# Fp4 rounding split between VectorE and GpSimd, and local attention with pre-scaled rotation tables and folded squares

### What does this kernel compute?

```python
def fp4_quant_dequant(x):                 # blocks of 16 along the last dimension
    scale = jnp.maximum(jnp.max(jnp.abs(xb), -1, keepdims=True) / 6.0, 1e-12)
    xn = xb / scale
    idx = jnp.searchsorted(_MID, jnp.abs(xn))      # 7 thresholds, 8 magnitudes
    return (_GRID[idx] * jnp.sign(xn) * scale).reshape(shape)
fp4_linear = lambda x, w: einsum(fp4_quant_dequant(x), fp4_quant_dequant(w))
# sixth sublayer: fp4_linear(silu(fp4_linear(x, w_gate)) * fp4_linear(x, w_up), w_down)

def attn_layer(x, Wqkv, qs, ksc, Wo):     # eighth sublayer, 6 times, with an ffn_layer after each
    q, k, v = heads(x @ Wqkv)             # 16 heads of 64
    q = l2norm(q) * qs;  k = l2norm(k) * ksc
    q = q * cos * scale + rotate_half(q) * sin * scale
    k = k * cos / scale + rotate_half(k) * sin / scale
    return local_attention(q, k, v) @ Wo  # windows of 32, each sees itself and the one before
```

### Which lines change?

Fp4: the gates run two tiles ahead instead of one, the down product of a tile comes after the rounding of the next; the last three operations of each rounding of activations go to GpSimd; eight copies of transposed inputs go from VectorE to ScalarE. Local: the per-head scales are multiplied into the rotation tables on ScalarE once a quarter (the unscaled tables are loaded from DRAM each quarter), so that `rope` has three operations in place of four; GpSimd adds the two halves of the squares, so that `sums` has four matmuls in place of eight; the orders of work in the four engines' lists are changed.

```diff
 def round_fp4(core, e, tag, mag, sign, out, other, n, slot=None):
 ...
     ts(mag, mag, 5.0, 4.0, ALU.is_gt, ALU.mult).then_inc(*e.did())
+    if slot is not None:
+        ts(scale, scale, 0.5, None, ALU.mult).then_inc(*e.did(("levels",) + tag))
+        return
     chain()
     tt(out, out, mag, ALU.add).then_inc(*e.did())
     chain()
     stt(out, out, 0.5, sign, ALU.mult, ALU.mult).then_inc(*e.did())
     chain()
     tt(blocks(out), blocks(out), spread(scale), ALU.mult).then_inc(*e.did(tag))
+def scale_fp4(core, e, tag, mag, sign, out, n, slot):
+    tt, k = core.nc.gpsimd.tensor_tensor, n // QBLK
+    e.eng.wait_ge(*e.after("levels", *tag))
+    tt(out, out, mag, ALU.add).then_inc(*e.did())
+    e.eng.wait_ge(*e.last())
+    tt(out, out, sign, ALU.mult).then_inc(*e.did())
+    e.eng.wait_ge(*e.last())
+    tt(blocks(out), blocks(out), fp4_scale(core, slot, n).unsqueeze(2).broadcast_to([P, k, QBLK]),
+       ALU.mult).then_inc(*e.did(tag))
 ... fp4_tensor
-    up(0)
-    for g in range(TILES):
-        if g + 1 < TILES:
-            up(g + 1)
-        <down of g>
+    up(0)
+    up(1)
+    for g in range(TILES):
+        if g:
+            down(g - 1)
+        if g + 2 < TILES:
+            up(g + 2)
+    down(TILES - 1)
 ... fp4_vector
     gated(0)
+    gated(1)
     for g in range(TILES):
-        if g + 1 < TILES:
-            gated(g + 1)
         dve.wait_ge(*e.after("split", g))
         round_fp4(core, e, ("hq", g), ..., n, 4 + g % 2)
-        down(g)
+        if g:
+            down(g - 1)
+        if g + 2 < TILES:
+            gated(g + 2)
+    down(TILES - 1)
 ... LocalTensor.sums
-        pe.wait_ge(*e.after("squares", f, name, GROUPS - 1))
-        for n in range(2):
-            for g in range(GROUPS):
-                mm = matmul(bank[32 * g:32 * g + 32, 0:QTOK], spread, u["sq"][g][:, n * QTOK:(n + 1) * QTOK], start=n == 0, stop=n == 1)
+        pe.wait_ge(*e.after("folded_squares", f, name, GROUPS - 1))
+        for g in range(GROUPS):
+            mm = matmul(bank[32 * g:32 * g + 32, 0:QTOK], spread, u["sq"][g][:, 0:QTOK], start=True, stop=True)
 ... LocalScalar, four calls a quarter
+    def table(self, f, name, j):
+        for k in range(2):
+            c = k if j == 0 else 2 - 2 * k
+            ins = self.nc.scalar.activation(out[:, k * QTOK:(k + 1) * QTOK], base, ACT.Copy, scale=s[:, c:c + 1])
 ... LocalVector.rope
-        stt(part(0), x[0], s[:, 0:1], cos, ALU.mult, ALU.mult).then_inc(*e.did())
-        stt(part(1), x[1], s[:, 1:2], cos, ALU.mult, ALU.mult).then_inc(*e.did())
-        stt(part(2), x[1], s[:, 2:3], sin, ALU.mult, ALU.mult).then_inc(*e.did())
-        stt(part(3), x[0], s[:, 0:1], sin, ALU.mult, ALU.mult).then_inc(*e.did(("freed", f, name, g)))
+        tt(m[:, 0:2 * QTOK], bank, cos, ALU.mult).then_inc(*e.did())
+        tt(m[:, 2 * QTOK:3 * QTOK], bank[:, QTOK:2 * QTOK], sin[:, 0:QTOK], ALU.mult).then_inc(*e.did())
+        tt(m[:, 3 * QTOK:4 * QTOK], bank[:, 0:QTOK], sin[:, QTOK:2 * QTOK], ALU.mult).then_inc(
+            *e.did(("freed", f, name, g)))
 ... LocalPool, eight calls a quarter
+    def fold_squares(self, f, name, g):
+        self.pool.wait_ge(*e.after("squares", f, name, g))
+        self.nc.gpsimd.tensor_tensor(sq[:, 0:QTOK], sq[:, 0:QTOK], sq[:, QTOK:2 * QTOK], ALU.add).then_inc(
+            *e.did(("folded_squares", f, name, g)))
 ... local_pool
+            p.fold_squares(f, "K", 0..3)
             p.add(f, "K", 0..3)
+            p.fold_squares(f, "Q", 0..1)
             p.add(f, "Q", 0)
+            p.fold_squares(f, "Q", 2..3)
             p.add(f, "Q", 1..2)
             p.keep_last(f)
-            p.add(f, "Q", 3)
             p.scale(f, "K", 0..2)
+            p.add(f, "Q", 3)
             p.scale(f, "K", 3)
             p.scale(f, "Q", 0..3)
 ... local_vector
             v.rope(f, "K", 0)
-            v.normalise((f - 1) % QUARTERS, 1)
             v.rope(f, "K", 1)
             v.rope(f, "K", 2)
+            v.normalise((f - 1) % QUARTERS, 1)
+            v.guard(f, "K")
             v.rope(f, "K", 3)
```

More of the change, by code:

```diff
@@ L1222, with fp4_scale, round_fp4 @@
 SLOT = 2048
-def round_fp4(core, e, tag, mag, sign, out, other, n, weights_of_sign=True):
+def fp4_scale(core, slot, n):
+    return core.small[:, slot * P:slot * P + n // QBLK]
+def round_fp4(core, e, tag, mag, sign, out, other, n, slot=None):
     nc, sm = core.nc, core.small
@@ L1317, in up, with down @@
             core.product(e, core.to_dve, [(u["xq_t"][:, a:a + P], u["up_t"])], cols=HID)
-    up(0)
-    for g in range(TILES):
-        if g + 1 < TILES:
-            up(g + 1)
+    def down(g):
         pe.wait_ge(*e.after("hq", g))
@@ L1347, in fp4_scalar @@
         core.found.at[("fp4", "x_parts", t)] = core.found.at[("fp4", *label)]
+    for t in range(TILES):
+        bank, label = core.drain(e, core.to_act)
+        nc.scalar.activation(u["xq_t"][:, tok(t)], bank, ACT.Copy).then_inc(*e.did(label))
+        core.found.at[("fp4", "xq_t", t)] = core.found.at[("fp4", *label)]
     def silu(g):
@@ L1357, in silu, with split @@
             core.found.at[("fp4", "silu", g, j)] = core.found.at[("fp4", *label)]
-    silu(0)
-    for g in range(TILES):
-        if g + 1 < TILES:
-            silu(g + 1)
+    def split(g):
         act.wait_ge(*e.after("gated", g, 3))
@@ L1370, in fp4_scalar, with turn @@
             *e.did(("split", g)))
+    def turn(g):
         for k, (a, m) in enumerate(KC):
@@ L1376, in fp4_scalar @@
         core.found.at[("fp4", "h_t", g)] = core.found.at[("fp4", *label)]
+    silu(0)
+    silu(1)
+    split(0)
+    for g in range(TILES):
+        if g + 1 < TILES:
+            split(g + 1)
+        if g:
+            turn(g - 1)
+        if g + 2 < TILES:
+            silu(g + 2)
+    turn(TILES - 1)
     core.norm_act(e, "ln", u["y"], u["lnsq"], ("y",), "eps5")
@@ L1399, in fp4_vector @@
     core.found.at[("fp4", "wq_used")] = core.found.at[("fp4", *label)]
[L1400 to L1403, removed]
     def gated(g):
@@ L1424, in fp4_vector, with fp4_pool @@
         round_fp4(core, e, ("hq", g), u["mag"](g)[:, 0:n], u["sign"](g)[:, 0:n], u["q"](g)[:, 0:n],
-                  u["other"](g)[:, 0:n], n)
-        down(g)
-    core.norm_dve(e, "ln", u["y"], u["lnsq"], core.x, ("y",))
+                  u["other"](g)[:, 0:n], n, 4 + g % 2)
+        if g:
+            down(g - 1)
+        if g + 2 < TILES:
+            gated(g + 2)
+    down(TILES - 1)
+    core.norm_dve(e, "ln", u["y"], u["lnsq"], core.x, ("y",))
+    e.leave()
+def fp4_pool(core, e):
+    u, n = fp4_buffers(core), 4 * HID
+    core.begin(e, "fp4")
+    for g in range(4):
+        cut = slice(g * SEQ, (g + 1) * SEQ)
+        scale_fp4(core, e, ("xq", g), core.b[0][:, cut], core.b[1][:, cut], core.b[2][:, cut], SEQ, g)
+    for g in range(TILES):
+        scale_fp4(core, e, ("hq", g), u["mag"](g)[:, 0:n], u["sign"](g)[:, 0:n], u["q"](g)[:, 0:n], n, 4 + g % 2)
     e.leave()
@@ L1972, in local_shapes @@
               (("cos_q", cos * scale), ("sin_q", sin * scale), ("cos_k", cos * inv), ("sin_k", sin * inv))}
+    tables = {f"{n}_{q}": a[:, q * QTOK:(q + 1) * QTOK] for q in range(QUARTERS) for n, a in tables.items()}
     q, k = np.arange(P)[:, None], np.arange(2 * WIN)[None]
@@ L2041, in local_buffers @@
         vo=cut(b[3], 2048, 2048).rearrange("p (r c) -> p r c", r=4),
-        table=[cut(b[4], n * SEQ, SEQ) for n in range(4)],
+        table=[cut(b[4], n * 2048, 2048).rearrange("p (n j t) -> p n j t", n=2, j=2) for n in range(2)],
+        base=[cut(b[0], 3840, QTOK)] + [cut(core.small2, n * QTOK, QTOK) for n in range(2)] + [cut(even, 4608, QTOK)],
         prob=[cut(b[5], n * 1024, 1024).rearrange("p (c k) -> p c k", c=HEADS) for n in range(2)],
@@ L2071, in ffn_w, with base_in @@
     return core.wbuf[1][0:rows, at + a:at + (m if n is None else a + n)]
+def base_in(core, st, sp, f):
+    at = (f + 2) % QUARTERS * 4 * QTOK
+    for n, dst in enumerate(local_buffers(core)["base"]):
+        sp.dma_start(dst, core.dram["tables"][:, at + n * QTOK:at + (n + 1) * QTOK]).then_inc(
+            *st["base"].loaded(("base", f) if n == 3 else None))
 def shifted_load(sp, dst, Z, start, n, first):
@@ L2102, in entry_sync @@
         low.then_inc(*st["xs"].loaded("xs" if q else None))
+    sp.wait_ge(*e.after("table", 2, "Q", 1))
+    base_in(core, st, sp, 3)
     for name, n in (("K", 0), ("Q", 1)):
@@ L2157, in local_sync @@
             slot = (f + 2) % 4
+            pf, kw = earlier(f)
+            hold(core, e, *e.after("table", pf, "Q", 1, **kw))
+            base_in(core, st, sp, f)
             if f == 2:
@@ L2392, in entry_scalar @@
     core.nc.scalar.preload_act_table_set(LN_EXP)
+    e.eng.wait_ge(*e.after("scale"))
+    for name in NAMES:
+        for j in range(2):
+            a.table(2, name, j)
     for name in NAMES:
@@ L2396, in entry_scalar @@
         a.inverse(3, name)
+    for name in NAMES:
+        for j in range(2):
+            a.table(3, name, j)
     for d in range(DEPTH):
```

(107 more changed lines are left out.)

45 lines of the change are left out of this document (17 added, 28 removed).

### What does the profiler show before the change?

How to read it: one execution, slowest core, us unless ns; L and a number is a source line. 1 busy time by engine, 2 the same in 40 slices (tenths; PEclk the granted TensorE clock), 3 DMA queues, 4 the chain that set the end, 5 groups by cost and what they waited for, 6 DMA issues and landing times. The chain is left out here.

```text
span 8272.2 us, 238749 instructions
## 1 busy us (share of the span) xinstructions
PE 6963.6 (84%) x91001; PEld 4056.2 (49%) x91001; DVE 6292.9 (76%) x14037; ACT 2558.4 (31%) x4951; POOL 3060.0 (37%) x3870
## 2 busy tenths in 40 slices
PE   4999999999975753687875999999999999999997
PEld 3666666666631221253343555555555555555554
DVE  8777777777767566696884787787887888887876
ACT  2111111111133321313213344444444443444444
POOL 0333333333300000030201555555555555555553
PEclk7999999999987866888978999999999999999999
DMA  0000000000000000000003121111211121211111
GB/s 21 1 1 1 0 0 0 1 0 1 0 5 1 4 11 0 0 1 1 1 1 109 53 59 53 56 56 53 59 53 56 56 60 57 59 53 56 56 55 63
DMA packets 156918, 242.42 MB, mean 29 GB/s; under 512 B 21616, under 2 KB 136848, under 8 KB 150160
## 3 DMA queue, kind: packets, MB, share of 16 engines
q1 hardware_dynamic: 155920, 228.45, 9.2%
HBM read 186.66 MB, written 13.66 MB: 24 GB/s over the span
## 5 line engine op out<-in xcount | busy, mean ns | idle before, releaser
L2832 POOL TENSOR_TENSOR big<-big 128x512 f32<-128x512 f32 x388 | 496.2, 1279 | 1769.8 <-DVE big L2670 1709.5
L2842 POOL TENSOR_TENSOR big<-big 128x512 f32<-128x512 f32 x776 | 1081.2, 1424 | 18.7 <-DMA big<-norms 3.9
L834 POOL TENSOR_TENSOR big<-big 128x128 f32<-128x128 f32 x1024 | 415.4, 406 | 1342.3 <-DVE big L780 1341.9
L2234 PE MATMUL banks<-hidden,big 128*128 128x256 f32 x3104 | 812.1, 399 | 73.1 <-DMA hidden<-big 36.2
L600 ACT ACTIVATE banks<-banks 128x128 f32<-128x128 f32 x1024 | 268.3, 262 | 1825.9 <-DVE banks L763 1825.9
L489 PE MATMUL banks<-big 128*128 128x256 f32 x2050 | 733.8, 440 | 62.3 <-ACT big L574 60.0
L2298 PE MATMUL banks<-big,hidden 128*32 128x512 f32 x6144 | 784.5, 603 | 0.0
L1933 POOL TENSOR_TENSOR big<-big 128x448 f32<-128x448 f32 (+10 forms) x160 | 142.5, 891 | 1717.9 <-DVE weights_odd L1797 1645.9
L2277 PE MATMUL banks<-big 32*32 32x64 f32 (+1 forms) x49152 | 637.7, 223 | 135.8 <-issue 135.5
L2234 PEld LDWEIGHTS banks<-hidden,big 128*128 128x128 f32 x3104 | 558.4, 192 | 391.6 <-issue 87.3
L2277 PEld LDWEIGHTS banks<-big 32*32 32x32 f32 x49152 | 524.8, 104 | 405.6 <-issue 405.3
(11 more groups left out here) (358 smaller groups left out, 13818.0 us busy)
## 6 DMA issues: line engine op xcount, KB each, us to landing
big<-norms SPq DMA_DIRECT2D x776, 128.0 KB, 2.9
big<-qk SPq DMA_DIRECT2D x50, 512.0 KB, 4.5
big<-vo SPq DMA_DIRECT2D x25, 1024.0 KB, 5.6
weights_odd<-ffn SPq DMA_DIRECT2D x25, 537.5 KB, 4.4
hidden<-big SPq DMA_DIRECT2D x171, 64.0 KB, 12.9
hidden<-big SPq DMA_DIRECT2D x25, 256.0 KB, 3.0
hidden<-big SPq DMA_DIRECT2D x25, 255.8 KB, 3.7
big<-pairs SPq DMA_DIRECT2D x6, 1024.0 KB, 11.3
```

Of the source, the lines that this page charges most:

```text
L834: nc.gpsimd.tensor_tensor(full(u["kS"][s % 2]), full(S), by(u["ko_c"]), ALU.mult).then_inc(*e.did(("kS", s)))
L2234: mm = self.nc.tensor.matmul(bank[:, n * QTOK:(n + 1) * QTOK], u["w" + name.lower()][:, (2 * g + n) * P:(2 * g + n + 1) * P], u["xs"][:, a ...
L2832: self.nc.gpsimd.tensor_tensor(dst, cos, sin, ALU.add).then_inc(*e.did(("turned_pair", f, name, g)))
L2842: self.nc.gpsimd.tensor_tensor(x, x, u["norms"][:, n, g].unsqueeze(1).broadcast_to([P, 2, QTOK]), ALU.mult).then_inc(*e.did(("scaled", f, ...
```

### What were the times without the change?

| what | value |
|---|---|
| median of 3 runs | 8272.07 us |
| the profiled execution's own time; its span | 8273.95 us; 8272.2 us |
| mean granted TensorE clock | 0.925 |
| TensorE busy over the span | 6963.6 us (84%) |
| VectorE | 6292.9 us (76%) |
| ScalarE | 2558.4 us (31%) |
| GpSimd | 3060.0 us (37%) |
| chain of waits: TensorE; VectorE | 37%; 4% of the span |

### What happened to the run time?

Run time went down by 2.2%.

| | before | after |
|---|---|---|
| median of 4 runs | 8273.17 us | 8092.93 us |
| lowest to highest | 8266.29 to 8284.68 | 8075.51 to 8100.78 |
| profiled execution; its span | 8273.95; 8272.2 us | 8075.51; 8073.7 us |
| mean granted TensorE clock | 0.925 | 0.932 |

The ratio is 0.978, with a 95% interval of 0.9768 to 0.9792: 180 us less. The forecast was 8042 us, and its range of 7960 to 8140 holds the time.

What follows compares the result with a forecast made beforehand. TensorE was taken to bound the local stage and VectorE the fp4 stage: 8272 less 155 us (local) less 75 us (fp4) gave 8042 us, range 7960 to 8140, with faster by over 0.2% at 0.93.

Steps and rivals of the forecast that it cites:

- 155 us less: Local stage: sums of squares save 205 us, less 50 us charged for quarter 0.
- sums of squares cost 56.6 + 56.6 us, half of it saved is 205 us: Local stage, TensorE: four matmuls in place of eight save 2.13 us a quarter, 205 us over 96 quarters.
- GpSimd's added work costs 2 us in quarter 0: Local stage: GpSimd rises to 27.6 us a quarter; scaled queries may come late in 24 short quarters, charged 50 us.
- rope gets shorter, but I count nothing for it: Local stage: rope, at 475 ns an operation, gets shorter, but VectorE had slack, so nothing is counted.
- the prediction's strongest way to a slower time: Local stage: GpSimd's load and contention delay scaled keys and queries 3.5 us a quarter net, 336 us; 8533 us; slower 0.05.
- Fp4, 75 us forecast: Fp4 stage, bound by VectorE: operations and copies leaving it and the new order, less contention and latency, save about 75 us.
- the charge of 35 + 15 us: Fp4 stage: 35 us for slower VectorE operations beside busy GpSimd, 15 us for GpSimd's longer latency at both ends.
- For the order and the copies the forecast leaves about 71 us: Fp4 stage: copies save VectorE 5 us; the order removes most of its 67.3 us wait for the down product.

### Why was the prediction right, and where it was wrong?

The time, forecast at 8042 us, came out at 8092.93, within the range and on the right side. That is luck in part. In the local stage 155 us less were forecast and 104 measured, but from other parts: the sums were counted at 205 us where by themselves they give 69 (131 are lost when the folding is taken out of the changed kernel), the 50 us charged to quarter 0 did not arise there, and the shorter rope and the new order of the lists, both counted at nothing, are worth some 34 us and cost about 71.

**What made the kernel faster.** Of 198.5 us between the profiled spans, 104 are in the local stage and 89 in fp4. In the local stage the cause is GpSimd's adding of the squares' halves (the folding) together with the new order, neither by itself: folding alone makes the kernel 3.3% slower, the new order alone costs about 71 us, the changed kernel without folding is 131 us slower than with it (of 5.8 us a turn, 4.5 are longer sums, 1.0 of that because they ran at the lower clock, and 1.4 idle time), and the changed kernel with the old order is 1.5% slower than the one before. No run has the folding and the new order with the old rope. Of the 4.34 us that a turn lost, 2.75 are the shorter sums. In fp4 the cause is the order: with it and all rounding on VectorE the stage takes 299.5 us, against 387.7 before and 298.5 in the changed kernel.

**Step "sums of squares cost 56.6 + 56.6 us, half of it saved is 205 us": wrong size.** The two rows of the profile were added, but they cover the same time: the matmuls run side by side and are listed by the tile they read. The whole line has 57.28 us of TensorE in 1000 us, 2.16 us a quarter. Undisturbed, the two sums of a quarter went from 1.00 + 0.86 to 0.57 + 0.57 us: 0.72 us, 69 us over 96 quarters, a third of the forecast. The Trainium skill, "TensorE: Matmul & The Clock Gate", section "The mechanism", says that matmuls on different tiles of the array run concurrently; the trace agrees, with records that start within 10 to 20 ns of one another and take 0.64 us each at the lower clock, 0.41 at the higher.

**Step "GpSimd's added work costs 2 us in quarter 0": wrong place.** The load was forecast well, 27.6 us of GpSimd a quarter for 28.1 measured (773.52 us in 27.5 quarters). But quarter 0 gained most, 35.39 to 31.32 us; its wait for the transposed probabilities went from 2.34 to 0.90 us. Quarters 2 and 3, with a feed-forward half in them, gained nothing (38.38 to 38.66, 39.74 to 40.20): there TensorE's gaps in the scores, in which it waits for no engine, grew from 1.27 us and none to 2.0 us each (in quarter 3 one of 1.38 us in the attend went). These gaps end with the arrival of an instruction packet (see the last section). That they grew because 256 instead of 192 short matmuls stand in a row is not borne out: with an attend set between them the gaps fell from 55.2 to 33.6 us in 1000, but in quarters 0 and 1; in quarters 2 and 3 they were 2.51 and 2.37 us. What they cost was not measured, as that run brought new waits and was 165 us slower.

**Step "rope gets shorter, but I count nothing for it": missed.** With rope's four operations and the unscaled tables back, the changed kernel without folding was 34 us slower still (8280.21 against 8246.24; 18 us between the two profiled executions), and TensorE's projections in quarter 1 waited 2.00 us for rope against 1.39. VectorE's slack over a stretch did not keep TensorE from waiting for it at single places.

**What the prediction didn't see at all: the order of the local lists.** It counted nothing for them. In the old ones the last fold of the queries lands behind an addition on GpSimd, TensorE waits 2.2 us for it in every quarter, and often runs at 1.2 GHz behind it: with folding alone 4 x 2.2 = 8.9 us of waiting in a turn, and 14.68 us at the lower clock where there were 5.80, about 4.4 us lost at half the rate; a turn takes 163.33 against 151.81 us. The new lists set three values and the masks between the last query projection and its sums. So the prediction's strongest way to a slower time, GpSimd late in every quarter with 8533 us, is real (8559.43 us with folding alone), but what comes late is the last fold for the sums and not, as it said, the scaled keys and queries; the order is what keeps it off.

**Fp4, 75 us forecast and 89 measured: the offload right, the order counted too low.** For the operations that leave VectorE the forecast had 54 us, less 50 for slower VectorE operations and GpSimd's latency, 4 us in all; with all of them back on VectorE the stage took 299.5 us against 298.5, so they are worth 1 us. Beside GpSimd, VectorE's remaining operations took 41 us longer than without it (in each of 8 tiles the 88-element scaling 2018 ns against 206 and the product that follows 3170 against 1625, 3.4 us), and its waits were 10 us longer: the charge of 35 + 15 us was right in sum. For the order and the copies the forecast leaves about 71 us; they gave 88. The wait for the down product fell from 67.3 to 8.0 us with the rounding on VectorE (15.0 in the changed kernel), and VectorE's other waits, for TensorE's products and ScalarE's splits, which the forecast left out, by 21 us.

The timeline of the changed kernel shows the form of the contention:
```profile
3164.90 1.62 DVE L1241 TENSOR_REDUCE small<-big 128x88 f32<-128x1408 f32 x1
3165.80 3.15 POOL L1279 TENSOR_TENSOR big<-big 128x1408 f32<-128x1408 f32 x1
3166.56 2.45 DVE L1243 TENSOR_SCALAR small<-small 128x88 f32<-128x88 f32 x1
3169.02 2.59 POOL L1281 TENSOR_TENSOR big<-big,small 128x1408 f32<-128x1408 f32 x1
3169.04 0.70 DVE L1245 RECIPROCAL small<-small 128x88 f32<-128x88 f32 x1
3169.78 3.31 DVE L1247 TENSOR_TENSOR big<-big,small 128x1408 f32<-128x1408 f32 x1
```
The scaling ends when GpSimd's operation does (3169.0), the product ends 1.5 us after GpSimd's next (3171.6), which is nearly its own 1.6 us; the reduction and the reciprocal between are not slowed. The Trainium skill, "SBUF — State Buffer", section "Who interferes with whom", says that VectorE and GpSimd share a port pair under an exclusive lock, which VectorE needs for a second SBUF input or in a two-port mode, and that a reduction never contends. The trace agrees: the product, which reads two inputs from SBUF, and the scaling waited, the reduction and the reciprocal did not. In which mode the scaling ran no row shows.

### What carries over to other kernels?

Rows of a profile that name different input tiles of the same line may be one stretch of time: before adding them, ask for the line's busy time in the window, or look at the timeline. When work moves to another engine, find the instruction that waits for its last piece and count what stands between, in that engine's own list; the same folding made the kernel 3.3% slower in one order and 1.6% faster in the other. And a gap on TensorE can have a second price, the clock behind it: with folding alone the time at 1.2 GHz rose from 5.80 to 14.68 us a turn. It does not follow from idle time as such, as the run with the moved attend had 19.11 us idle a turn and 5.12 at 1.2 GHz.

### What did the runs show of the hardware?

- TensorE stops for about 2 us in runs of short matmuls (scores, 32x64, each with its weight load) without waiting for an engine. In the changed kernel it does so in each of the four quarters of a turn, at a fixed place in each, and it consumes 256 such pairs in 2.8 us. The instruction queue fetched 683 packets, 11.19 MB, over the span. The trace ties the gaps to them: between 4600 and 8000 us TensorE has 92 gaps over 0.9 us for which no engine is named, and every one ends 1.20 to 1.58 us after a packet of that queue landed (83 gaps and 1.20 to 1.59 us before the change), while the gaps that an engine ends lie anywhere from 0.05 to 5.8 us behind one. So TensorE waits there for instructions, as far as a trace can show it; no run changed their supply.
- In the kernel with folding alone, gaps of 2.2 us before the sums were followed by a mean clock of 0.77 over the 4 us around them; with the gaps gone, in the changed kernel, a turn has 4.61 us at the lower level. (With the same local code in the kernel with all fp4 rounding on VectorE it was 7.17, so a few us differ from one execution to another.)
- GpSimd's additions of 512 columns took 1431 and 1364 ns on average (into the two tiles they read from) where they had taken 1279. No run isolates why.
